# A graph-attention kernel: message weights also written to PSUM, and the destination one-hot table kept in DRAM as bf16 and built during the first node phase

## The edit

The separate one-hot stage goes. In node phase 0, each slot also builds two groups of both tables on VectorE, and ScalarE's queue stores both to DRAM, the node table now as bf16. In every edge pass the node table of a group comes by DMA into one of two bf16 buffers, where ScalarE expanded it before. In passes in which VectorE multiplies messages, ScalarE computes the exponential a second time, into PSUM, and VectorE's multiply reads its weights there; the rescaling factor `rho` moves from SBUF to PSUM in all passes. To free a PSUM bank, the logits of sources and destinations share one.

```diff
-def make_onehots(nc, st, io, sb):
-    GE = GROUP * P
...
-                v.tensor_tensor(flat[:, p, :, :], sb["iota"][:, :].unsqueeze(1).to_broadcast([P, GROUP, P]),
-                                sb["dst_in_block"][:, bass.ds(g * GROUP, GROUP)].unsqueeze(2).to_broadcast(
-                                    [P, GROUP, P]), ALU.is_equal).then_inc(st["oh_flat"].sem, 1)
-                dve.wait_ge(*st[f"oh_in{p}"].at(16 * (k + 1)))
-                v.tensor_scalar(sb["onehot_T"][:, bass.ds(g * GE, GE)], rows[:, p, :], sb["lane"][:, 0:1], None,
-                                ALU.is_equal).then_inc(st["oh_used"].sem, 1)
...
 def node_phase(nc, st, io, sb, n):
...
+        if n == 0:
+            GE = GROUP * P
+            dst_bcast = tmp("dst_bcast", [P, 2, GE], BF16)
+            flat = tmp("onehot_bytes", [P, 2, GROUP, P], U8)
+            of_nodes = tmp("onehot_nodes", [P, 2, GE], BF16)
...
+        def groups_at(behind, ahead=0):
+            if n != 0:
+                return []
+            t = behind(-ahead, always=True)
+            return [(2 * t.no + p, p, t.no) for p in range(2)
+                    if t.first >= 0 and (not t.known or 2 * t.no + p < GROUPS)]
...
+                for g, p, _ in groups_at(behind, 1):
+                    sp.wait_ge(*st["oh_used"].at(g - 1))
+                    sp.dma_start(dst_bcast[:, p, :], io["dst_local"][bass.ds(g * GE, GE)].partition_broadcast(
+                        P)).then_inc(st[f"oh_in{p}"].sem, 16)
...
+                for g, p, k in groups_at(behind):
+                    dve.wait_ge(*st[f"oh_out{p}"].at(32 * k))
+                    v.tensor_tensor(flat[:, p, :, :], sb["iota"][:, :].unsqueeze(1).to_broadcast([P, GROUP, P]),
+                                    sb["dst_in_block"][:, bass.ds(g * GROUP, GROUP)].unsqueeze(2).to_broadcast(
+                                        [P, GROUP, P]), ALU.is_equal).then_inc(st["oh_flat"].sem, 1)
+                    dve.wait_ge(*st[f"oh_in{p}"].at(16 * (k + 1)))
+                    v.tensor_scalar(of_nodes[:, p, :], dst_bcast[:, p, :], sb["lane"][:, 0:1],
+                                    None, ALU.is_equal).then_inc(st["oh_used"].sem, 1)
...
+                for g, p, _ in groups_at(behind):
+                    act.wait_ge(*st["oh_flat"].at(g + 1))
+                    act.dma_start(io["onehot"][bass.ds(g * P, P), :],
+                                  flat[:, p, :, :].rearrange("p s d -> p (s d)")).then_inc(st[f"oh_out{p}"].sem, 16)
+                    act.wait_ge(*st["oh_used"].at(g + 1))
+                    act.dma_start(io["onehot_T"][bass.ds(g * P, P), :], of_nodes[:, p, :]).then_inc(
+                        st[f"oh_out{p}"].sem, 16)
...
 def edge_pass(nc, st, io, sb, n):
...
-        onehot_T = tmp("onehot_T", [P, GROUP, P], BF16)
+        onehot_T = tmp("onehot_T", [P, 2, GROUP, P], BF16)
...
-        rho = tmp("rho", [P, H])
-        ps_el_all = c.enter_context(nc.psum_tensor(f"e{n}_ps_el", [P, 512], F32))
+        ps_logits = c.enter_context(nc.psum_tensor(f"e{n}_ps_logits", [P, 512], F32))
+        ps_weights = c.enter_context(nc.psum_tensor(f"e{n}_ps_weights", [P, 512], F32))[:, 0:R8]
...
-        ps_er_all = c.enter_context(nc.psum_tensor(f"e{n}_ps_er", [P, 512], F32))
...
-        ps_rho = ps_rho_all[:, 0:H]
+        ps_rho, rho = ps_rho_all[:, 0:H], ps_rho_all[:, 64:64 + H]
...
+                sp.wait_ge(*st["er_ps"].at(g - 1))
+                sp.dma_start(onehot_T[:, p, :, :].rearrange("p s e -> p (s e)"),
+                             io["onehot_T"][bass.ds(g * P, P), :]).then_inc(st[f"turned{p}"].sem, 16)
...
-                        dve.wait_ge(*st["weights"].at(u + 1))
+                        dve.wait_ge(*st["weights_ps"].at(u + 1))
                         v.tensor_tensor(per_head(R[:, s, 0:F], H), per_head(R[:, s, 0:F], H),
-                                        R[:, s, F:F + H].unsqueeze(2).to_broadcast([P, H, D]), ALU.mult).then_inc(
+                                        ps_weights[:, s:R8:GROUP].unsqueeze(2).to_broadcast([P, H, D]),
+                                        ALU.mult).then_inc(
                                             st["message"].sem, 1)
...
+                pe.wait_ge(*st["added"].at(GROUP_UNITS * (count - 2) + 1))
                 nc.tensor.matmul(ps_rho, onehot[0:1, q, 0, :], drop[0:1, q, :], start=True, stop=True).then_inc(
                     st["rho_ps"].sem, 1)
...
-            def turned(g):
-                act.wait_ge(*st["er_ps"].at(g))
-                nc.scalar.activation(onehot_T[:, :, :].rearrange("p s e -> p (s e)"),
-                                     sb["onehot_T"][:, bass.ds(g * GE, GE)], ACT.Copy).then_inc(
-                                         st["turned_sb"].sem, 1)
...
+                    if dve_steps:
+                        act.wait_ge(*st["message"].at(len(dve_steps) * (g - 1)))
+                        nc.scalar.activation(ps_weights, diff[:, :], ACT.Exp).then_inc(st["weights_ps"].sem, 1)
```

More of the change, by code:

```diff
@@ L452, in known @@
     def known(s):
-        fn(lambda lag: Tile(s - lag) if 0 <= s - lag < BLOCKS else None)
+        fn(lambda lag, always=False: Tile(s - lag) if always or 0 <= s - lag < BLOCKS else None)
     for s in range(-1, first):
@@ L458, in slots_of_nodes @@
         for j in range(NODE_RING):
-            fn(lambda lag: Tile(first + j - lag, i))
+            fn(lambda lag, always=False: Tile(first + j - lag, i))
     for s in range(first + rounds * NODE_RING, BLOCKS + last_lag):
@@ L859, in slot @@
                                          ACT.Copy).then_inc(st["table_sb"].sem, 1)
+                for g, p, _ in groups_at(behind):
[5 more added lines that the diff above has]
+                        st[f"oh_out{p}"].sem, 16)
             if L or joined:
                 slots_of_nodes(slot, act, n)
+            if n == 0:
+                for p in range(2):
+                    act.wait_ge(*st[f"oh_out{p}"].at(32 * ((GROUPS + 1 - p) // 2)))
         if L:
@@ L948, in edge_pass @@
         drop = tmp("drop", [P, 2, H])
-        rho = tmp("rho", [P, H])
-        ps_el_all = c.enter_context(nc.psum_tensor(f"e{n}_ps_el", [P, 512], F32))
+        ps_logits = c.enter_context(nc.psum_tensor(f"e{n}_ps_logits", [P, 512], F32))
+        ps_weights = c.enter_context(nc.psum_tensor(f"e{n}_ps_weights", [P, 512], F32))[:, 0:R8]
         ps_sum = [c.enter_context(nc.psum_tensor(f"e{n}_ps_sum{b}", [P, 2048 // sum_bufs], F32))
                   for b in range(sum_bufs)]
-        ps_er_all = c.enter_context(nc.psum_tensor(f"e{n}_ps_er", [P, 512], F32))
         ps_chain = c.enter_context(nc.psum_tensor(f"e{n}_ps_chain", [P, 512], F32))
         ps_rho_all = c.enter_context(nc.psum_tensor(f"e{n}_ps_rho", [P, 512], F32))
-        ps_el = ps_el_all[0:R8, 0:P]
-        ps_el_turned = ps_el_all[0:EL_COLUMNS, 0:P]
-        ps_er = ps_er_all[:, 0:GROUP * 3 * H].rearrange("p (s h c) -> p s h c", h=H, c=3)
+        ps_el = ps_logits[0:R8, 0:P]
+        ps_el_turned = ps_logits[0:EL_COLUMNS, 0:P]
+        ps_er = ps_logits[:, P:P + GROUP * 3 * H].rearrange("p (s h c) -> p s h c", h=H, c=3)
         ps_top = ps_chain[:, 0:R8]
@@ L1096, in exponents @@
                 v.drain()
-                dve.wait_ge(*st["weights"].at(u))
+                dve.wait_ge(*st["weights_ps" if dve_steps else "weights"].at(u))
                 v.tensor_tensor(diff[:, :], logit[:, 0:R8], logit[:, R8:2 * R8],
@@ L1120, in rescale @@
                 v.tensor_tensor(per_head(A[:, 0:F], H), per_head(A[:, 0:F], H),
-                                rho[:, :].unsqueeze(2).to_broadcast([P, H, D]), ALU.mult)
-                v.tensor_tensor(A[:, F:F + H], A[:, F:F + H], rho[:, :], ALU.mult)
+                                rho.unsqueeze(2).to_broadcast([P, H, D]), ALU.mult)
+                v.tensor_tensor(A[:, F:F + H], A[:, F:F + H], rho, ALU.mult)
                 v.drain()
@@ L1195, in pick_destination_logits @@
             def pick_destination_logits(c, ahead):
-                g = c.no + ahead
+                g, p = c.no + ahead, (c.p + ahead) % 2
                 blocks = blocks_of(mybir.EngineType.PE, g)
                 pe.wait_ge(*st["er_sb"].at(g))
-                pe.wait_ge(*st["turned_sb"].at(g + 1))
+                pe.wait_ge(*st[f"turned{p}"].at(16 * (c.half + (c.p + ahead) // 2 + 1)))
                 for s in range(GROUP):
                     mm = nc.tensor.matmul(
-                        ps_er[:, s, :, :].rearrange("p h c -> p (h c)"), onehot_T[:, s, :],
+                        ps_er[:, s, :, :].rearrange("p h c -> p (h c)"), onehot_T[:, p, s, :],
                         er_parts[:, bass.ds(blocks[s // UNIT] * H, H), :].rearrange("p h c -> p (h c)"),
@@ L1289, in scale_of_sums @@
                     act.wait_ge(*st["added"].at(GROUP_UNITS * (g - 3) + 1))
-                    nc.scalar.activation(rho[:, :], ps_rho, ACT.Exp,
+                    nc.scalar.activation(rho, ps_rho, ACT.Exp,
```

(16 more changed lines are left out.)

## The program it belongs to

```python
hh = (x @ W).reshape(n, H, D)
s_src = jnp.einsum('nhd,hd->nh', hh, a_src)
s_dst = jnp.einsum('nhd,hd->nh', hh, a_dst)
scores = jax.nn.leaky_relu(s_src[src] + s_dst[dst], negative_slope=0.2)
m = jax.ops.segment_max(scores, dst, num_segments=n)
e = jnp.exp(scores - m[dst])
denom = jax.ops.segment_sum(e, dst, num_segments=n)
alpha = e / denom[dst]
msgs = hh[src] * alpha[:, :, None]
out = jax.ops.segment_sum(msgs, dst, num_segments=n).reshape(n, H * D)
...
h = jnp.maximum(_layernorm(x, axis=-1), 0.0)
x = x + _L0_gnn_ref(h, edge_index, ...)
```

## Baseline

| stage | window, us | PE busy | DVE busy | ACT busy | POOL busy | PE clock | DMA share | GB/s |
|---|---|---|---|---|---|---|---|---|
| edge pass 0 (8 heads of 32) | 282 to 830 | 464.16 | 369.21 | 371.49 | 421.60 | 0.70 | 0.44 | 120 |
| edge pass 1 (8 heads of 64) | 1000 to 1690 | 592.60 | 538.94 | 567.15 | 500.35 | 0.96 | 0.70 | 193 |
| edge pass 2 (1 head of 256) | 1800 to 2330 | 474.03 | 259.06 | 289.52 | 388.82 | 0.71 | 0.43 | 116 |
| edge pass 3 (1 head of 256) | 2440 to 3010 | 495.06 | 282.34 | 300.32 | 405.01 | 0.69 | 0.43 | 116 |
| edge pass 4 (4 heads of 128) | 3090 to 3760 | 580.46 | 489.64 | 462.98 | 476.82 | 0.96 | 0.69 | 195 |
| edge pass 5 (1 head of 256) | 3860 to 4440 | 495.75 | 280.22 | 305.39 | 416.80 | 0.71 | 0.42 | 114 |

### Profiler output for the unedited kernel

The page is one execution under the profiler, slowest core; times in us unless marked ns, Lnnn a source line. Parts: engine busy times, 40 slices in busy tenths (PEclk is TensorE's granted clock), DMA queues, the critical chain, the costliest instruction groups (busy, mean ns, idle before and its releaser), DMA issues. The chain is left out here.

```text
span 4493.7 us, 77826 instructions
## 1 busy us (share of the span) xinstructions
PE 3503.5 (78%) x15162; PEld 2499.1 (56%) x15163; DVE 2852.0 (63%) x9332; ACT 2523.0 (56%) x7448; POOL 2783.9 (62%) x2900
## 2 busy tenths in 40 slices
PE   0058988856988996889876989875999996588884
PEld 0035656534666675666654666653766665466663
DVE  7756666676887875444444545457777777545445
ACT  0046676636888885555543555532777773355552
POOL 0057777536777752777744777733777771477772
PEclk9977677777999997777677667768999998777776
DMA  4554444336777752444436444436777773444444
GB/s 172 161 150 120 119 121 121 101 120 194 205 204 204 205 158 73 119 119 119 118 103 177 119 118 120 118 106 195 206 205 207 204 206 89 105 120 119 119 119 130
DMA packets 330842, 650.24 MB, mean 145 GB/s; under 512 B 70969, under 2 KB 199322, under 8 KB 330202
## 3 DMA queue, kind: packets, MB, share of 16 engines
q0 software_dynamic: 155168, 467.51, 38.4%
q1 hardware_dynamic: 165344, 172.72, 12.7%
q10 hardware_dynamic: 10202, 8.69, 0.6%
HBM read 590.86 MB, written 57.78 MB: 144 GB/s over the span
## 5 line engine op out<-in xcount | busy, mean ns | idle before, releaser
L1009 POOL DMA_INDIRECT e_rows<-dram_rows_table,src_of x2640 | 2669.1, 1011 | 1092.5 <-issue 708.3
L1231 PE MATMUL e_ps_sum<-e_rows,e_onehot 128*128 128x260 f32 (+3 forms) x7040 | 2323.2, 473 | 35.4 <-DVE acc L1130 20.1
L1231 PEld LDWEIGHTS e_ps_sum<-e_rows,e_onehot 128*128 128x128 f32 x7040 | 1484.7, 228 | 318.8 <-issue 55.5
L1306 ACT ACTIVATE e_rows<-e_rows 128x64 f32<-128x64 f32 (+3 forms) x5500 | 1612.1, 377 | 0.2
L1278 ACT ACTIVATE e_onehot_T<-onehot_nodes 128x1024 bf16 (+1 forms) x330 | 348.6, 1056 | 1127.2 <-PE e_ps_er L1202 1070.6
L1130 DVE TENSOR_TENSOR acc<-acc,e_ps_sum 128x520 f32 (+3 forms) x1320 | 672.5, 509 | 276.0 <-PE e_ps_sum L1231 129.4
L1049 DVE TENSOR_TENSOR_SCAN e_ps_el<-e_pens,e_ps_el 8x128 f32<-8x128 bf16 (+2 forms) x330 | 138.0, 418 | 400.6 <-PE e_ps_el L1192 400.6
L1313 ACT ACTIVATE e_onehot<-e_bytes_in 128x1024 f32<-128x1024 uint8 x330 | 345.2, 1046 | 41.6 <-PE e_ps_sum L1231 41.5
L874 PE MATMUL n_ps_hT<-ident,n_h 128*128 128x128 f32 x400 | 80.7, 307 | 344.6 <-DVE n_h L592 279.0
L1111 DVE TENSOR_TENSOR e_rows<-e_rows 128x512 f32<-128x512 f32 (+1 forms) x660 | 346.5, 561 | 0.0
L809 POOL TENSOR_TENSOR n_small<-n_small,eps 128x1 f32<-128x1 f32 x125 | 35.4, 283 | 454.7 <-DVE n_small L586 353.4
(11 more groups left out here) (161 smaller groups left out, 3448.1 us busy)
## 6 DMA issues: line engine op xcount, KB each, us to landing
e_rows<-dram_rows_table,src_of POOLq DMA_INDIRECT x2640
e_bytes_in<-dram_onehot SPq DMA_DIRECT2D x330, 128.0 KB
e_pens<-dram_pen SPq DMA_DIRECT2D x1265, 8.0 KB
dst_bcast<-dram_dst_local SPq DMA_DIRECT2D x55, 256.0 KB, 3.8
ea_in<-in_edge_attr SPq DMA_DIRECT2D x4, 3136.0 KB, 11.1
dram_rows_table<-n_tb SPq DMA_DIRECT2D x75, 128.5 KB, 2.6
dram_x_mid<-n_x_out SPq DMA_DIRECT2D x75, 128.0 KB, 2.1
n_in_x<-dram_x_mid SPq DMA_DIRECT2D x75, 128.0 KB, 2.5
```

The lines of the kernel that those rows point to most:

```text
L1009: nc.gpsimd.indirect_dma_start(out=rows[r][:, s, 0:L.row], out_offset=None, in_=io[f"rows{n}"][:, :], in_offset=bass.IndirectOffsetOnAxis( ...
L1231: mm = nc.tensor.matmul(ps_sum[k % sum_bufs][:, 512 * h:512 * h + HALF], onehot[:, q, s, :], rows[r][:, s, HALF * h:HALF * (h + 1)], start ...
L1306: m = nc.scalar.activation(R[:, s, h * D:(h + 1) * D], R[:, s, h * D:(h + 1) * D], ACT.Copy, scale=R[:, s, F + h:F + h + 1])
```

## Measured

The kernel now needs 2.8% less time.

The changed kernel takes 4365.6 us (median of 4 runs, 4364.8 to 4367.3), the kernel before 4489.38 us beside it: a ratio of 0.972, 95% interval 0.9707 to 0.9733. The spans of the profiled executions fell by 130.7 us, from 4493.7 to 4363.0.

A forecast was written before the change was run, and what follows sets the result against it. The prediction took GpSimd's gathers to set the pace in the edge passes. From 4488 us it took 125 for freed gathers and 27 for the fused node phase, giving 4336 us, range 4265 to 4415.

The forecast's parts named there:

- Main cause: Edge passes with messages on VectorE: message multiplies with all operands in SBUF hold up gathers; weights in PSUM end this, 125 us.
- the full 166 us: Passes with messages on VectorE: surplus gather time, 35 + 74 + 57 us, of which not all was expected back.
- another limit: Pass 1: TensorE's load and 256 KB a group of added DMA keep a group at 10.5 us, not 10.0.
- the surplus has one cause: Passes with messages on VectorE: only gathers starting beside the message multiply are slowed, to 2.04 us against 0.95 beside the accumulation.
- Off the path: Edge passes: ScalarE's removed conversion (1056 ns a group) and second exponential (about 0.3 us) do not matter; one-head passes win nothing.
- the node phase: Before the edge passes: one-hot stage fused into node phase takes some 165 us where both took 192, 27 us less.
- the wait for stores: Fused node phase: stores of 384 KB a group, with about 131 us of VectorE work, make some 165 us.

## Afterwards

### Why the prediction was right, and where it was not

**Main cause, as predicted in kind.** The time fell because VectorE stopped holding up GpSimd's gathers. A gather that starts while VectorE multiplies or rescales with both inputs in SBUF is made to wait: before the change a gather that started 0.05 us into a pair of message multiplies (1.27 us) took 2.04 us, after it, with the weights read from PSUM and the multiplies no shorter, 0.95. The mean gather fell from 1027, 1115 and 1076 ns in the three passes with messages on VectorE (pass 0 with 8 heads of 32, pass 1 with 8 of 64, pass 4 with 4 of 128) to 946 to 948, the figure of the passes without. The old kernel with the weights written to PSUM as well and read there by VectorE, and nothing else of the change but the shared bank for the logits, took 4375.93 us where it took 4482.0, a ratio of 0.9764, against 0.972 for the whole change; the same edit with the second copy of the weights in SBUF took 4479.52, a ratio of 1.0002.
**The size in the edge passes was close, in part by luck.** Forecast were 30 + 45 + 50 = 125 us in the three passes, not the full 166 us that the gathers lost, because another limit would show in the wide ones (passes 1 and 4). Measured were 34.8 + 44.4 + 39.2 = 118.4 us, and 4.1 more in the one-head passes; that pass 0 gave 4.8 us more and pass 4 gave 10.8 less than forecast cancels in part. The other limit is real: in pass 1 a group now takes 10.5 us (580.14 us over 55 groups), where eight gathers need 10.0 (eight times 0.95 + 0.30), and gathers wait 35.5 us for the sums that free their buffer, 6.1 before. The forecast gave two reasons for it, TensorE's load and the added transfers of the node table. The second isn't needed: in the old kernel with the weights in PSUM, which has no such transfers, the pass took 581.08 us. The first fits: within the pass TensorE was busy for 528.32 of 570 us in the changed kernel.

```profile
core 0: us, PE busy (x) PEld busy (x) DVE busy (x) ACT busy (x) POOL busy (x), PEclk, DMA share, GB/s
1000.00:1570.00 570.00, 528.32 (x2675) 400.54 (x2676) 484.50 (x1356) 475.23 (x1869) 409.00 (x433) 0.97 0.81 245
```

That gathers wait for sums is shown; which link between VectorE and TensorE sets the 10.5 us was not tested.

**The step that failed: "the surplus has one cause".** The prediction laid the whole surplus to the message multiplies. There are two such operations, the multiply by the weights and the rescaling of the accumulator by rho, and what they cost doesn't add. With the weights put back into SBUF and rho left in PSUM the changed kernel took 4388.93 us, a ratio of 0.9792 to the old kernel where the whole change has 0.972: pass 0 lost 31 us, the two wide passes 3 us in all. With rho in SBUF as well it took 4459.39 us, with 623 and 604 us in the wide passes, as before the change (625 and 607). So in pass 0 the multiply's weights decide, and in the wide passes either move alone was enough: with only the weights in PSUM they took 581 and 565 us, with only rho there 580 and 572.

The trace shows the two rhythms of pass 1. With both in SBUF, the multiplies begin just before a gather starts, it is held for 1.1 us, and VectorE then waits for the gathered rows to land (39.6 us over the pass). With rho in PSUM the same multiplies begin 0.79 us before the gather, hold it for 0.34 us, and VectorE no longer waits for rows (4.1 us, once at the start): eight gathers at 1013 ns and 0.30 us between them just fill 10.5 us, what the group takes with no gather held. That rho's place selects the rhythm while the weights lie in SBUF is shown by the pair of kernels that differ in nothing else. Rho's own hold is small (with the weights in PSUM and rho in SBUF a gather of this pass takes 970 ns, 24 more than with both in PSUM, or about 0.2 us a group of eight). How so small a delay tips the pass from one rhythm into the other was not isolated; that VectorE's wait for the rows keeps its next multiplies at the same place against the gathers is argued from these offsets.

**Off the path, as predicted.** ScalarE's conversion, 348.6 us of work, bought nothing in the passes: with the second copy of the weights and rho in SBUF, the three passes took 1803.1 us together without it and 1802.0 with it. The one-head passes were won by nothing large: 0.4 to 3.0 us.

**The other step that failed: the node phase.** Fusing the one-hot stage into it was to save 27 us, by 165 us for the two where they took 192. The stretch up to the first gather shrank by 1.6 us (283.48 to 281.93; in three altered kernels with the same phase the first gather came at 275.37 to 277.83). The term that was too small is the wait for stores: the forecast allowed 34 us above VectorE's 131 us of work, but VectorE worked for 115.75 of the 192 us and so stood idle for 76, and 59.3 of these it waited for the stores of the node table from two groups back, whose buffer it needed again, with stores landing after 4.6 us. Four buffers brought the first gather forward by 26.5 us and the kernel to 4342.74, ratio 0.9695. Nor were the buffers all: with four, the DMA moved 295 GB/s at a share of 0.87 and VectorE waited 33.7 us for loads. This phase is most of what the whole forecast missed: 4336 us were forecast, 4365.6 measured, 29.6 more, and 25.4 us of the 27 did not come.

### What to carry to other kernels

When a queue of indirect DMAs sets the pace, look in the timeline at the gathers that last longer than their fellows and at what VectorE runs when they start; one operand in PSUM instead of SBUF can free them at no cost to VectorE (here ScalarE paid with a second exponential). Do not book each such operation's loss as its own gain: here, in the wide passes, either change alone gave nearly all, and only kernels with each part alone show it. Work moved into a phase with idle engines still brings its stores along; count the time to landing against the number of buffers, not only the engine's busy time.

### What the runs showed of the hardware beyond that

How long a gather is held depends on where it starts within the multiplies: 2.04 us when it started 0.05 us in, 1.29 when it started 0.79 us in, 0.95 undisturbed. In each case the surplus is a little under what was left of the pair (1.22 us left, 1.09 longer; 0.47 left, 0.34 longer), and both gathers ended 0.82 us after the pair's end; so the gather goes on near the pair's end and not between its two multiplies. A gather that started beside a rescaling with rho in SBUF, 0.49 us into its 0.69, ended 0.81 us after it. The same Trainium skill page, "SBUF — State Buffer", in its section "SBUF: two separate sides", has the loser of this port blocked fully instead of slowed; the offsets here agree.

A gather that is well under way was not held here. In pass 1 of the kernel before, a gather was already 0.32 us under way when a pair of multiplies with all operands in SBUF began: it took 0.95 us as if undisturbed, and the pair took 1.28.

```profile
1303.44 0.95 POOL L1009 DMA_INDIRECT e_rows<-dram_rows_table,src_of  x1 [0.30 <-issue]
1303.76 1.28 DVE L1111 TENSOR_TENSOR e_rows<-e_rows 128x512 f32<-128x512 f32 x2
```

VectorE's comparison that builds the node table takes 0.48 us with a bf16 output and took 0.753 with bytes, from the same bf16 input of 128x1024.
